# Attention stage: both scores of a unit issued together, ScalarE's passes over a projected tile split over two units, projections ahead of outputs in first steps

### Which function is being tuned?

```python
q = _split(lora_linear(x, Wq, bq, Bq, Aq))      # 16 heads of 32
k = _split(lora_linear(x, Wk, bk, Bk, Ak))
v = _split(lora_linear(x, Wv, bv, Bv, Av))
scores = jnp.einsum('bhqd,bhkd->bhqk', q, k) * SCALE
attn = jax.nn.softmax(scores, axis=-1)
out = jnp.einsum('bhqk,bhkd->bhqd', attn, v)
B, H, L, hd = out.shape
out = out.transpose(0, 2, 1, 3).reshape(B, L, H * hd)
return lora_linear(out, Wo, bo, Bo, Ao)
```

### Which lines change?

Three things change. TensorE issues the second score of a unit straight behind the first, ahead of the maximum tiles and the fillers. ScalarE scales a projected tile in the unit in which it ends and copies it to float16 one unit later, behind that unit's exponentials, and GpSimd's part also comes a unit later. In the first step of a batch (g = 0) the four query and key tiles come ahead of the four output tiles, with unit 22 (before: 25) as the last for the first kind and 28 for the second.

```diff
--- before.py
+++ after.py
@@ -1258,10 +1258,10 @@
         tiles, ends = [], {}
         if g == 0:
             tiles = [("v", 6, 3), ("v", 7, 3)]
+            tiles += [("q", t, 3) for t in range(4)]
             if not is_first(b):
                 tiles += [("o", t, 3) for t in range(TT)]
-            tiles += [("q", t, 3) for t in range(4)]
-            ends = {"v": HALF_UNITS - 3, "q": 25}
+            ends = {"v": HALF_UNITS - 3, "q": 22, "o": 28}
         if g == 1:
             if not is_first(b):
                 tiles = [("o", t, 3) for t in range(TT, TILES)]
@@ -1568,7 +1568,7 @@
                         half, kt, pair = e // HALF_UNITS, e % HALF_UNITS // 2, e % 2
                         if 1 <= kt < POOLED:
                             sum_probs(n, half, kt, pair)
-                        for kind, t, _, _, ends in plan[e][0] + plan[e][1]:
+                        for kind, t, _, _, ends in plan[e - 1][0] + plan[e - 1][1] if e else ():
                             if kind == "q" and ends:
                                 qk_low(n + 2, t)
                         if has_previous(b, g) and e == z_unit(b, g, 1) + 1:
@@ -1593,16 +1593,18 @@
                 act.wait_ge(x_turned, b * 2 * KT + t + 1)
                 nc.scalar.copy(x_hi[:, k, half * CHUNK:(half + 1) * CHUNK], bank).then_inc(x_hi_made, 1)
 
-            def qk_high(m, use, parity, group, t, bank):
-
-
-                which, half = t % 2, t // 2
+            def qk_scaled(m, group, t, bank):
+                which = t % 2
                 act.wait_ge(qk_ready, 4 * m + t + 1)
 
                 need(act, qk_split, 4 * m + t - 1)
                 lift = QUERY_LIFT / WEIGHT_LIFT if which == 0 else 1.0 / WEIGHT_LIFT
                 nc.scalar.activation(qk_full[:, t % 2], bank, ACT.Identity, scale=lift,
                                      bias=bias_cols[:, which, group:group + 1]).then_inc(qk_full_made, 1)
+            def qk_high(m, use, parity, t):
+
+
+                which, half = t % 2, t // 2
                 act.wait_ge(qk_full_made, 4 * m + t + 1)
 
                 if not (isinstance(m, int) and m < 1):
@@ -1648,9 +1650,11 @@
             for t in range(2 * KT):
                 x_high(0, t, spare_bank(t))
             for t in range(4):
-                qk_high(0, 0, 0, 0, t, spare_bank(t))
+                qk_scaled(0, 0, t, spare_bank(t))
+                qk_high(0, 0, 0, t)
             for t in range(4):
-                qk_high(1, 1, 1, 1, t, fill_ps[:])
+                qk_scaled(1, 1, t, fill_ps[:])
+                qk_high(1, 1, 1, t)
             max_rows_out(0, 0)
             stack_max(0, 0, 1)
 
@@ -1678,7 +1682,10 @@
                             x_high(b + 1, t, spare_bank(t))
                         for kind, t, _, _, ends in plan[e][0] + plan[e][1]:
                             if kind == "q" and ends:
-                                qk_high(n + 2, b * 2 + (g + 1) // 2 + 1, g % 2, (g + 2) % GROUPS, t, fill_ps[:])
+                                qk_scaled(n + 2, (g + 2) % GROUPS, t, fill_ps[:])
+                        for kind, t, _, _, ends in plan[e - 1][0] + plan[e - 1][1] if e else ():
+                            if kind == "q" and ends:
+                                qk_high(n + 2, b * 2 + (g + 1) // 2 + 1, g % 2, t)
 
             over_batches(act, body)
             z_high(STEPS - 1, 1, GROUPS - 1)
@@ -1979,6 +1986,7 @@
                             taken = (b, g, n, "r", 0)
                         tiles = list(max_tiles(g, e)) if has_next(b, g) else []
                         score(n, g, e, 0)
+                        score(n, g, e, 1)
                         for t in tiles[:1]:
                             max_scores(b, g, n + 1, t)
                         for t in turns(b, g, e):
@@ -1986,7 +1994,6 @@
                                 pe.wait_ge(x_split, (b + 1) * 2 * KT + t - 3)
                             turn(b + 1, t, spare_bank(t))
                         taken = fill(b, g, n, plan[e][0], taken)
-                        score(n, g, e, 1)
                         for t in tiles[1:]:
                             max_scores(b, g, n + 1, t)
                         taken = fill(b, g, n, plan[e][1], taken)
```

### Where does the old version spend its time?

How to read it: one execution, slowest core, us unless ns; L and a number is a source line. 1 busy time by engine, 2 the same in 40 slices (tenths; PEclk the granted TensorE clock), 3 DMA queues, 4 the chain that set the end, 5 groups by cost and what they waited for, 6 DMA issues and landing times. The chain is left out here.

```text
span 3067.2 us, 36337 instructions
## 1 busy us (share of the span) xinstructions
PE 2661.5 (87%) x13043; PEld 1260.2 (41%) x13043; DVE 1602.9 (52%) x2058; ACT 1163.6 (38%) x1825; POOL 1005.9 (33%) x555
## 2 busy tenths in 40 slices
PE   7999920999999846899998998899998876999998
PEld 6888820555555522222232322222332212444443
DVE  3555569544447454566555655566555523344334
ACT  2221211222222211566545664556555662222221
POOL 0000025000000011577756776566855781000000
PEclk9999965999999958899999999999999998999999
DMA  3121122310102031121202221111202202000100
GB/s 124 42 82 55 55 93 76 127 31 28 55 27 81 18 106 45 39 79 42 79 22 70 70 78 35 51 64 51 65 22 67 72 1 112 28 28 28 52 31 28
DMA packets 88289, 172.97 MB, mean 56 GB/s; under 512 B 10945, under 2 KB 11073, under 8 KB 87745
## 3 DMA queue, kind: packets, MB, share of 16 engines
q1 hardware_dynamic: 84576, 166.10, 16.6%
q10 hardware_dynamic: 3552, 4.79, 0.5%
HBM read 107.57 MB, written 63.05 MB: 56 GB/s over the span
## 5 line engine op out<-in xcount | busy, mean ns | idle before, releaser
L1628 ACT ACTIVATE att_probs<-att_score_ps,att_exp_scale 128x512 f32<-128x512 f32 x1024 | 674.0, 686 | 514.7 <-PE att_score_ps L1883 506.6
L1721 DVE TENSOR_REDUCE att_row_max<-att_max_ps 128x1 f32<-128x1024 f32 x512 | 609.1, 1218 | 339.6 <-PE att_max_ps L1866 336.9
L1530 POOL TENSOR_TENSOR att_prob_sums<-att_prob_sums,att_probs 128x1024 f32<-128x1024 f32 x256 | 598.3, 2353 | 79.6 <-ACT att_probs L1628 78.8
L1883 PE MATMUL att_score_ps<-att_queries,att_keys 98*128 98x512 f16 x1024 | 387.4, 393 | 56.9 <-ACT att_probs L1628 42.8
L1866 PE MATMUL att_max_ps<-att_keys,att_queries 96*128 96x512 f16 x1024 | 312.2, 387 | 60.0 <-DMA att_keys<-att_key_rows 33.1
L836 POOL TENSOR_TENSOR ffn_var_eps<-ffn_moments,ffn_eps 128x4 f32<-128x4 f32 x16 | 3.2, 199 | 1006.9 <-DVE ffn_moments L940 1006.9
L1896 PE MATMUL att_mix_ps<-att_probs,att_v 128*32 128x512 f32 x2048 | 279.1, 630 | 3.3 <-DVE att_z L1753 3.2
L1883 PEld LDWEIGHTS att_score_ps<-att_queries,att_keys 98*128 98x128 f16 x1024 | 95.6, 97 | 410.8 <-ACT att_probs L1628 278.0
L1526 POOL TENSOR_TENSOR att_prob_sums<-att_probs 128x1024 f32<-128x1024 f32 x64 | 149.5, 2357 | 318.6 <-ACT att_probs L1628 318.6
L869 ACT ACTIVATE ffn_gated<-ffn_gate_ps,gate_scale 128x512 f32<-128x512 f32 x96 | 66.2, 690 | 380.8 <-PE ffn_up_ps L1024 377.8
L973 DVE TENSOR_TENSOR ffn_hidden<-ffn_up_ps,ffn_gated 128x512 f32<-128x512 f32 x88 | 60.8, 690 | 259.0 <-ACT ffn_gated L869 259.0
(11 more groups left out here) (209 smaller groups left out, 4753.7 us busy)
## 6 DMA issues: line engine op xcount, KB each, us to landing
ffn_x_tok<-after_stage SPq DMA_DIRECT2D x16, 1024.0 KB, 7.6
att_x_tok<-after_stage SPq DMA_DIRECT2D x16, 1024.0 KB, 9.2
att_queries<-att_query_rows SPq DMA_DIRECT2D x32, 384.0 KB, 5.0
att_keys<-att_key_rows SPq DMA_DIRECT2D x32, 384.0 KB, 6.5
ternary_raw<-in_L_ffn_w SPq DMA_DIRECT2D x3, 2816.0 KB, 18.3
ret_x_t<-in_L_attn_x_T SPq DMA_DIRECT2D x8, 1024.0 KB, 7.1
ret_x_tok<-in_L_attn_x SPq DMA_DIRECT2D x8, 1024.0 KB, 5.4
after_stage<-ret_total SPq DMA_DIRECT2D x8, 1024.0 KB, 5.1
```

Of the source, the lines that this page charges most:

```text
L1530: nc.gpsimd.tensor_tensor(sums, sums, probs[:, kt % RING, heads], ALU.add).then_inc(pooled, 1)
L1628: nc.scalar.activation(probs[:, kt % RING, PAIR * pair + i], score_ps[:, i], ACT.Exp, scale=exp_scale[:, 0:1]).then_inc(exp_made, 1)
L1721: nc.vector.tensor_reduce(row_max[:, t:t + 1], max_ps[:, t % 2], AX.XY, ALU.max, negate=True).then_inc(maxed, 1)
L1883: nc.tensor.matmul(score_ps[:, i], keys[:, g % 2, j, kt * P:(kt + 1) * P], queries[:, g % 2, j, half * CHUNK:(half + 1) * CHUNK], start=Tr ...
```

### How long did it take before?

| | us |
|---|---|
| median of three runs | 3060.92 (3060.15 to 3064.78) |
| profiled execution | 3068.95, span 3067.2 |
| PE busy | 2661.5 (87%) |
| DVE busy | 1602.9 (52%) |
| ACT busy | 1163.6 (38%) |
| POOL busy | 1005.9 (33%) |

### Did it help?

The edit saved 1.1% of the run time.

The changed kernel takes 3029.43 us (median of four, 3027.46 to 3030.00) against 3062.73 us: a ratio of 0.9892 with a 95% interval of 0.9880 to 0.9905, or 33 us less.

A forecast was written before the change was run, and what follows sets the result against it. The prediction took TensorE to bound the kernel, with gains only where it waits. Its terms, 13 + 4 - 2 - 3 = 12 us, gave 3049 us, range 3036 to 3062.

The forecast's parts named there:

- The key wait is the clearest gain: Attention stage, DMA bringing a step's keys: projections ahead of outputs store keys earlier, taking back 13 of 15.8 us.
- Both scores issued first gain nearly nothing: Attention units: issuing both scores first only moves work inside a full unit, so it gains nearly nothing.
- The split of ScalarE's two passes over a projected tile gives 4 us back to the exponentials: Attention stage: the two passes delay exponentials one at a time, giving back 4 of TensorE's 39.6 us exponential waits.
- Outputs late in the first steps cost 2 us: First steps: with outputs late, one copy like the 0.62 us pass comes near the step's end in three steps, 2 us.
- A new key wait in third steps costs 3 us: Third steps: keys' low half comes a unit later, so a new wait of about 0.7 us in four steps, 3 us.
- The strongest way to slower: Attention units: second score ahead of fill stops TensorE's queue, doubling 39.6 us while 15.8 go: 3085 us; slower overall 0.16.

### Why was the prediction wrong?

The direction was right and the gain was nearly three times the forecast: 33 us for 12, from 3062.73 to 3029.43 us. The main cause is the wait for the keys in the second step of each batch (a batch has four steps of 32 units, and TensorE asks for these keys in unit 4). The first step had projected those keys behind its outputs; with the projections ahead of them the keys' store leaves about 20 us earlier in the step (27.6 us ahead of the next step's start in place of 8.4; in the first batch, which has no outputs, 3 us earlier), and the wait is gone, with the half clock that came of it: 13.0 us of waiting and about 6.4 us of slow matmuls. With this order alone the kernel took 23 us less (3040.56 for 3063.60), and unit 4 of the second steps alone was 19.1 us shorter; and with the wait avoided in another way, by starting the second steps' row maxima in unit 7 in place of unit 4 with the other fillers of these steps moved little, it took 17.5 us less (3048.35 for 3065.80). The rest is the outputs' new place in the first steps and the joint scores; the split of ScalarE's two passes gave nothing.

Point by point:

- *The key wait is the clearest gain, 13 of 15.8 us come back.* The wait was the right one, but it was priced at no more than its own length, with nothing for the clock. Of the 15.8 us, 4.73 stood in a third step, which the order can't help, and a wait of 1.97 us lay ahead of the stretch that was read; that the second steps' waits also come to 13.0 us is luck. (The step that was read began at 1638.7, not near 1634, and the sync queue's wait for its store was 6.7 us; the one of 7.7 us belongs to a third step.) The second steps became 19.7 us shorter. The difference is the clock: around the ends of three of the four waits the granted clock was 0.50 for 3.4, 6.8 and 3.4 us. Of these 13.7 us 12.9 lie behind the waits, and half of that, 6.4 us, was lost while TensorE counted as busy (an estimate). 13.0 + 6.4 = 19.4. This is the term that was mis-sized most plainly. The Trainium skill, in "TensorE: Matmul & The Clock Gate", section "HAM oscillation — how this bites in real kernels", tells of a matmul kernel whose waits for DMA between bursts drop the array to half rate, and counts half of the time at that rate as lost; the trace agrees, with 0.50 in the 3.6 us behind a wait of 2.79 us, though the clock stayed at 1.00 behind one of 3.07 us.
- *Both scores issued first gain nearly nothing.* This step failed. The argument was that a full unit holds the same matmuls in any order, which is true of TensorE and says nothing of the engine behind it. With the joint scores alone the kernel took 17 us less (3046.19 us). ScalarE takes its list in order: in third steps its copies of x stood behind the second exponential, whose score stood behind 1.9 us of transposes, and they now begin 1.22 us after the first transpose in place of 2.75 (4.4 of the 7.6 us that third steps gained). In second steps the joint scores halved the key wait (6.6 us for 13.0). On top of the new order they are worth about 10 us (ratios of 0.9889 with and 0.9923 without them), though the intervals of these two just overlap.
- *The split of ScalarE's two passes over a projected tile gives 4 us back to the exponentials.* It didn't: their wait fell by under 2 us (40.3 with the split alone, 42.0 before). Alone it made the kernel 22 us slower (3085.45 us), because it sends the keys' stores out later: the key waits rose from 17.7 to 31.3 us. With the new order there is room for that, and with or without the split the kernel takes the same (3029.43 and 3028.46 us).
- *Outputs late in the first steps cost 2 us.* They gained. With the order alone the first steps were 8.5 us shorter. At the ends of three of them the clock had been 0.86 to 0.88 over the last 12 us, where little but scores waiting for ScalarE was left; with outputs in units 20 to 28 it is 1.00. Half of the time at half clock in those steps fell by 5.1 us, which is what the clock gives of the 8.5 (an estimate); TensorE's waits in the first steps fell by another 2.3 us (24.4 for 26.7).
- *A new key wait in third steps costs 3 us.* It came in two of them, with 1.10 and 1.27 us; a third wait of 4.63 us had been there before (4.73).
- *The strongest way to slower, that the second score holds up TensorE's queue until the exponentials' wait doubles,* didn't happen: 42.0 us before and 40.2 after, between 1250 and 2545.

What stays open: how much of the joint scores' gain in second steps is the earlier scaling of the projected tiles (2.0 of the 6.4 us of shorter waiting are only TensorE coming later to the tile that waits), and how much of that in third and fourth steps is the clock, which fell at slightly different places in each kernel's profile.

### What carries over to other kernels?

A wait of the bounding engine can be worth more than its length, by what the clock does behind it: read the granted clock of the few us behind each wait before pricing it, and look for thin stretches at the ends of stages, where fillers that could go anywhere keep the clock up. When an engine's list is reordered, follow the next engine's list too: what it must do first decides when everything behind it is released. And put work whose result goes through HBM and back ahead of work whose result is needed late.

### What did the runs show of the hardware?

The clock fell at waits that are not long: at the 2.79 us one, and not at the 3.07 us one of the batch before it, where the windows show 1.00 from 1646 to 1653:

```profile
1646.00:1650.00 4.00, 0.93 (x6) 0.21 (x4) 0.16 (x1) 1.04 (x2) 3.27 (x2) 1.00 1.01 268
1650.00:1653.00 3.00, 3.00 (x21) 0.83 (x22) 1.23 (x1) 0.69 (x1) 1.29 (x1) 1.00 1.02 322
```

Around the 2.79 us wait it fell 0.5 us before the wait's end. It also fell at ends of steps where no single wait passes 1.5 us and TensorE was busy for 9.8 to 10.0 of 12 us, part of that at half clock. And the store of the keys' three parts, issued from 1630.3 to 1632.9, held up the sync queue until 1644.4, 11.5 us after the last was issued. From 1628 to 1643.3 the DMA engines moved about 100 GB/s at a busy share of 0.24 to 0.30, 1.5 MB in all, which is the six parts of queries and keys. The two loads of stacked keys behind it took 5.1 and 6.7 us to land.
